# Expert tiles of half width: one product for the high and low rows side by side, sums on VectorE, one weight part split by GpSimd

## What was changed

In the narrow visits the high and low remainders of the rows lie side by side in one tile. One matmul of 256 columns multiplies the high weights by both, and a second one of 128 columns adds the low weights by the high rows: 16 matmuls in an up half in place of 24. VectorE adds the two 128-column halves with a reduction from PSUM into the tile that ScalarE's gelu then reads. For the second W1 part of a narrow visit GpSimd does the subtraction in place of VectorE, one visit ahead in its own order, behind the gathers and ahead of the scatter. Full visits compute as before.

```diff
--- before.py
+++ after.py
@@ -1948,8 +1948,7 @@
         wh = M7.ring("wh", 3, [128, 1024], FR)
         hh = M7.ring("hh", 2, [128, 4, TS], FR)
         hl = M7.ring("hl", 2, [128, 4, TS], FR)
-        xh = M7.ring("xh", 2, [128, 2, TS], FR)
-        xl = M7.ring("xl", 2, [128, 2, TS], FR)
+        xhl = M7.ring("xhl", 2, [128, 2, 2, TS], FR)
         gl = M7.ring("gl", 3, [128, 2, TS])
         wl = M7.ring("wl", 3, [128, 1024], FR)
         y1 = M7.ring("y1", 2, [128, 2, D])
@@ -1959,7 +1958,7 @@
         b2_ld = ring("tile_b2_loaded", 4)
         w2_ld = ring("tile_w2_loaded", 3)
         sy_st = sig("tile_y_added")
-        pe_t, v_t, a_t = sig("pe_tile"), sig("dve_tile"), sig("act_tile")
+        pe_t, v_t, a_t, g_t = sig("pe_tile"), sig("dve_tile"), sig("act_tile"), sig("pool_tile")
         ab4 = in_turn(banks[1:4])
         UNITS = []
         for i in range(VISITS):
@@ -1996,19 +1995,27 @@
                 n = UNIT[i, 1, half]
                 vh, vl = (t[n % 3][:, :].rearrange("p (k f) -> p k f", k=2) for t in (wh, wl))
                 for q_ in range(2):
-                    bank, was = ab4.take((i, half, q_), a_t, "gelu", i, half, q_)
+                    reader = (a_t, "gelu") if width(i) == TS else (v_t, "sum")
+                    bank, was = ab4.take((i, half, q_), *reader, i, half, q_)
                     if was:
                         pe.wait_ge(*was)
                     if q_ == 0:
-                        pe.wait_ge(*v_t.of("w", n))
+                        pe.wait_ge(*(g_t if by_pool(n) else v_t).of("w", n))
                         if half == 0:
                             pe.wait_ge(*v_t.of("xl", i))
                     for c in range(2):
                         fs = slice(128 * (2 * q_ + c), 128 * (2 * q_ + c) + 128)
+                        x, o = xhl[i % 2], bank[:, TS * c:TS * c + TS]
+                        if width(i) < TS:
+                            both, first = o.rearrange("p (l t) -> p l t", l=2), bank[:, TS * c:TS * c + width(i)]
+                            for k in range(2):
+                                pe.matmul(both, vh[:, k, fs], x[:, k, :, 0:width(i)], start=k == 0, stop=False)
+                                ins = pe.matmul(first, vl[:, k, fs], x[:, k, 0, 0:width(i)], start=False, stop=k == 1)
+                            continue
                         m = 0
-                        for ww, xx in ((vh, xh), (vh, xl), (vl, xh)):
+                        for ww, l in ((vh, 0), (vh, 1), (vl, 0)):
                             for k in range(2):
-                                ins = pe.matmul(bank[:, TS * c:TS * c + width(i)], ww[:, k, fs], xx[i % 2][:, k, 0:width(i)], start=m == 0, stop=m == 5)
+                                ins = pe.matmul(o, ww[:, k, fs], x[:, k, l, :], start=m == 0, stop=m == 5)
                                 m += 1
                     ins.then_inc(*pe_t.up("up", i, half, q_))
 
@@ -2041,6 +2048,10 @@
                 else:
                     down(i, half)
 
+        def by_pool(n):
+            i, kind, half = UNITS[n]
+            return (kind, half) == (1, 1) and width(i) < TS
+
         def freed(n):
             i, kind, half = UNITS[n]
             return ("up", i, half, 1) if kind == 1 else ("dn", i, half)
@@ -2066,6 +2077,8 @@
 
             def w_low(n):
                 i, kind, half = UNITS[n]
+                if by_pool(n):
+                    return
                 if n >= 3:
                     v.wait_ge(*pe_t.of(*freed(n - 3)))
                 src = w1_src(expert(i), half) if kind == 1 else w2_src(i, half)
@@ -2080,7 +2093,7 @@
             def x_low(i):
                 v.wait_ge(*a_t.of("xh", i))
                 w = slice(0, width(i))
-                v.tensor_tensor(xl[i % 2][:, :, w], banks[0].t[:, :].rearrange("p (k t) -> p k t", k=2)[:, :, w], xh[i % 2][:, :, w],
+                v.tensor_tensor(xhl[i % 2][:, :, 1, w], banks[0].t[:, :].rearrange("p (k t) -> p k t", k=2)[:, :, w], xhl[i % 2][:, :, 0, w],
                                 ALU.subtract).then_inc(*v_t.up("xl", i))
 
             w_low(0)
@@ -2090,6 +2103,12 @@
                 if n + 2 < len(UNITS):
                     w_low(n + 2)
                 if kind == 1:
+                    if width(i) < TS:
+                        for q_ in range(2):
+                            v.wait_ge(*pe_t.of("up", i, half, q_))
+                            both = ab4.of(i, half, q_)[:, :].rearrange("p (c l t) -> p c t l", c=2, l=2)
+                            v.tensor_reduce(gl[(2 * (2 * i + half) + q_) % 3][:, :, 0:width(i)], both, AX.X, ALU.add
+                                            ).then_inc(*v_t.up("sum", i, half, q_))
                     for q_ in range(2):
                         v.wait_ge(*a_t.of("hh", i, half, q_))
                         w = slice(0, width(i))
@@ -2134,7 +2153,7 @@
                 a.wait_ge(*pe_t.of("x", i))
                 if i >= 2:
                     a.wait_ge(*pe_t.of("up", i - 2, 1, 1))
-                a.copy(xh[i % 2][:, :, 0:width(i)], banks[0].t[:, :].rearrange("p (k t) -> p k t", k=2)[:, :, 0:width(i)]).then_inc(*a_t.up("xh", i))
+                a.copy(xhl[i % 2][:, :, 0, 0:width(i)], banks[0].t[:, :].rearrange("p (k t) -> p k t", k=2)[:, :, 0:width(i)]).then_inc(*a_t.up("xh", i))
 
             for s in (w1_ld, pad_st, *x3_st, *z_st):
                 a.wait_ge(*s.all())
@@ -2149,7 +2168,7 @@
                     for q_ in range(2):
                         m = 2 * (2 * i + half) + q_
                         g_ = gl[m % 3]
-                        a.wait_ge(*pe_t.of("up", i, half, q_))
+                        a.wait_ge(*(pe_t.of("up", i, half, q_) if width(i) == TS else v_t.of("sum", i, half, q_)))
                         if q_ == 0 and half == 0:
                             a.wait_ge(*b1_ld[i % 6].of(i))
                         if m >= 3:
@@ -2157,7 +2176,8 @@
                             a.wait_ge(*v_t.of("hl", j // 4, j // 2 % 2, j % 2))
                         for c in range(2):
                             cc = 4 * half + 2 * q_ + c
-                            ins = a.activation(g_[:, c, 0:width(i)], ab4.of(i, half, q_)[:, TS * c:TS * c + width(i)], ACT.Gelu, bias=b1c[i % 6][:, cc:cc + 1])
+                            pre = ab4.of(i, half, q_)[:, TS * c:TS * c + TS] if width(i) == TS else g_[:, c, 0:width(i)]
+                            ins = a.activation(g_[:, c, 0:width(i)], pre, ACT.Gelu, bias=b1c[i % 6][:, cc:cc + 1])
                         ins.then_inc(*a_t.up("gelu", i, half, q_))
                         a.wait_ge(*a_t.of("gelu", i, half, q_))
                         if q_ == 0 and i:
@@ -2171,6 +2191,14 @@
 
 
         def pool_stage4(g):
+            def w_low(n):
+                i, kind, half = UNITS[n]
+                if i == FIRST:
+                    g.wait_ge(*v_r3.of("part tiles"))
+                r = g.value_load(te[0:1, 0, ORDER[i]:ORDER[i] + 1], min_val=0, max_val=E1 - 1)
+                g.wait_ge(*a_t.of("w", n))
+                g.tensor_tensor(w_dst(wl[n % 3], kind), w1_src(r, half), w_dst(wh[n % 3], kind), ALU.subtract).then_inc(*g_t.up("w", n))
+
             def gather(i):
                 if i >= 3:
                     g.wait_ge(*pe_t.of("x", i - 3))
@@ -2191,6 +2219,8 @@
                 if 0 <= i - 4 < B:
                     g.dma_start(by_chunk(out[rows(i - 4), :]), bet[:, :].unsqueeze(1).to_broadcast([128, 2, D]), accum_op=ALU.add
                                 ).then_inc(*beta_st.up(i - 4, by=16))
+                if i + 1 < VISITS and by_pool(UNIT[i + 1, 1, 1]):
+                    w_low(UNIT[i + 1, 1, 1])
                 for tt in reversed(blocks(i)):
                     g.wait_ge(*(v_t if tt == blocks(i)[-1] else a_t).of("yw", i))
                     if i and tt == blocks(i)[-1]:
```

## The computation

```python
x = x + mlstm_cell(layernorm(x), ctx, ctx, ...)        # stage 1
x = x + expert_choice_ffn(layernorm(x), ...)           # stages 1 and 2
x = x + causal_attention(layernorm(x), ctx)            # stage 3
# stage 4 and 5, the part that is changed: 2 of 8 experts for each row
logits = jnp.einsum('btd,de->bte', x, Wg) + bg
top2_vals, top2_idx = jax.lax.top_k(logits, 2)
scores = jax.nn.softmax(top2_vals, axis=-1)
combine = jnp.einsum('btk,btke->bte', scores, jax.nn.one_hot(top2_idx, 8))
h = jax.nn.gelu(jnp.einsum('btd,edh->bteh', x, W1) + b1, approximate=False)
y = jnp.einsum('bteh,ehd->bted', h, W2) + b2
out = jnp.einsum('bted,bte->btd', y, combine)
x = layer_norm(x + out, gamma, beta)                   # D = 256, H = 1024, 4096 rows
```

## Baseline

| what | value |
|---|---|
| time, median of 3 | 1301.63 us (1299.57 to 1306.78) |
| profiled execution, its own time | 1300.89 us |
| its span | 1299.1 us |
| TensorE matmul (PE) busy | 1137.9 us, 88% |
| VectorE (DVE) busy | 921.0 us, 71% |
| ScalarE (ACT) busy | 804.9 us, 62% |
| GpSimd (POOL) busy | 648.9 us, 50% |
| granted TensorE clock in stage 4 (about 808 to 1250 us) | 1.00 |

### Profiler output for the unedited kernel

How to read it: one execution, slowest core, us unless ns; L and a number is a source line. 1 busy time by engine, 2 the same in 40 slices (tenths; PEclk the granted TensorE clock), 3 DMA queues, 4 the chain that set the end, 5 groups by cost and what they waited for, 6 DMA issues and landing times.

```text
span 1299.1 us, 24046 instructions
## 1 busy us (share of the span) xinstructions
PE 1137.9 (88%) x8296; PEld 1046.1 (81%) x8296; DVE 921.0 (71%) x1964; ACT 804.9 (62%) x1611; POOL 648.9 (50%) x581
## 2 busy tenths in 40 slices
PE   4779999998879999999979962999999999999950
PEld 2678787877858888888868851999999999999950
DVE  5677887687566666666537755788888878888857
ACT  3666566643235565665527541877888878788836
POOL 2435443443254556665344776355565645445326
PEclk8668999899999999999998765999999999999985
DMA  6544332221344687766656743567777765555539
GB/s 204 201 148 151 135 139 106 75 90 49 130 145 96 180 253 201 193 185 164 148 107 211 226 136 98 155 152 151 176 171 175 169 153 148 144 151 153 141 91 237
DMA packets 145593, 199.35 MB, mean 153 GB/s; under 512 B 29025, under 2 KB 121313, under 8 KB 138433
## 3 DMA queue, kind: packets, MB, share of 16 engines
q1 hardware_dynamic: 109472, 154.53, 36.6%
q0 software_dynamic: 35040, 42.75, 19.2%
q10 hardware_dynamic: 960, 0.54, 0.1%
HBM read 147.24 MB, written 50.53 MB: 152 GB/s over the span
## 4 chain that ended last, share of the span: by engine, by line
PE 72%; DVE 12%; POOL 5%; ACT 5%; issue 4%; DMA 2%; SPq 0%; DVEq 0%; ACTq 0%; POOLq 0%
PE quad L2011 17%; PE pb L2030 15%; PE quad L1200 13%; PE pb L1215 7%; PE quad L298 4%; PE pb L352 4%; PE pb L366 2%; DVE Dm L527 2%; POOL dSL L1882 2%; ACT Dm L839 1%; PE quad L1992 1%; PE pb L264 1%; PE quad L1480 1%; PE pb L1185 1%; PE pb L1518 1%
## 5 line engine op out<-in xcount | busy, mean ns | idle before, releaser
L2198 POOL DMA_INDIRECT dOUT<-y,es x71 | 116.9, 1646 | 197.1 <-DVE y L2109 184.4
L2030 PE MATMUL pb<-wh,hh 128*128 128x256 f32 x568 | 164.2, 289 | 0.3 <-DVE hl L2096 0.2
L2030 PE MATMUL pb<-wh,hl 128*128 128x256 f32 x568 | 160.6, 283 | 0.0
L2030 PE MATMUL pb<-wl,hh 128*128 128x256 f32 x568 | 160.6, 283 | 0.0
L1346 POOL DMA_INDIRECT dACC<-ye,idxJ x64 | 100.2, 1566 | 103.7 <-ACT ye L1310 54.7
L2160 ACT ACTIVATE gl<-quad,b1c 128x256 f32<-128x256 f32 (+1 forms) x312 | 124.5, 450 | 13.7 <-PE quad L2011 11.3
L2011 PE MATMUL quad<-xh,wh 128*128 128x256 f32 (+1 forms) x624 | 125.5, 283 | 1.5 <-DVE xl L2083 1.5
L2011 PE MATMUL quad<-xh,wl 128*128 128x256 f32 (+1 forms) x624 | 125.3, 282 | 0.0
L2011 PE MATMUL quad<-xl,wh 128*128 128x256 f32 (+1 forms) x624 | 125.2, 282 | 0.0
L2078 DVE TENSOR_TENSOR wl<-W,wh 128x1024 fp32r<-128x1024 f32 x78 | 95.2, 1221 | 40.7 <-ACT wh L2131 29.6
L2096 DVE TENSOR_TENSOR hl<-gl,hh 128x512 fp32r<-128x512 f32 (+1 forms) x156 | 98.9, 641 | 28.7 <-ACT hh L2165 26.2
(11 more groups left out here) (290 smaller groups left out, 3297.1 us busy)
## 6 DMA issues: line engine op xcount, KB each, us to landing
w2r<-in_W SPq DMA_DIRECT2D x39, 1024.0 KB, 5.7
MB<-dM SPq DMA_DIRECT2D x16, 1024.0 KB, 5.3
wraw<-in_Wg SPq DMA_DIRECT2D x16, 512.0 KB, 6.7
wraw<-in_Wu SPq DMA_DIRECT2D x16, 512.0 KB, 8.1
wraw<-in_Wd SPq DMA_DIRECT2D x16, 512.0 KB, 5.3
W<-in_W SPq DMA_DIRECT2D x8, 1024.0 KB, 11.2
b2c<-in_b SPq DMA_DIRECT2D x39, 128.0 KB, 3.1
xp<-in_x SPq DMA_DIRECT2D x16, 256.0 KB, 4.8
```

The costliest lines, as they stand in the source:

```text
L2030: ins = pe.matmul(bank.t[:, 0:256], a_[s][:, c, 128 * tt:128 * tt + 128], b_[n % 3][:, 256 * c:256 * c + 256], start=half == 0 and m == 0, ...
L2198: g.indirect_dma_start(out=dOUT[:, :], out_offset=bass.IndirectOffsetOnAxis(ap=es[i % 6][:, tt, 1:2].bitcast(U32), axis=0), in_=y1[i % 2][ ...
```

## Forecast, written ahead of the run

TensorE bounds the stage, but at the seven narrow visits VectorE's 1.3 us of net added work was expected to bind: 2.2 us lost less 0.4 kept, 1.8 a visit, 12.6 for seven, giving 1314 us, range 1296 to 1326.

## On the chip

Slower: a run takes 2.3% more time than it did.

With the change the kernel takes 1334.17 us, median of ten (1330.73 to 1339.24), against 1305.91 us for the kernel before beside it (1299.33 to 1307.83). The ratio is 1.0232, 95% interval 1.0209 to 1.0255: slower by 2.3%, or 28 us between the medians. The profiled execution has a span of 1330.5 us, 31.4 us more than before.

What follows compares the result with a forecast made beforehand.

Steps and rivals of the forecast that it cites:

- The products: Narrow up half on TensorE: 8 wide and 8 narrow products take 1.84 us, 0.79 us less.
- What of it arrives: Down product behind the first up half: it needs VectorE's weight part, so at most 0.4 us of the saving remains.
- The first half: First up half of a narrow visit: sums and their round trip delay preparation of later weights, put at 0.8 us.
- The second half: Down product needing the next W2 part: sums, gelu and rounding delay that part to near 916.7 us, 1.2 us lost.
- The sum: Total over seven narrow visits: 2.2 us lost less 0.4 kept, 1.8 us a visit, 12.6 us in all.
- The strongest way to the other side: VectorE's idle fifth around narrow visits absorbs the sums, both savings count, time 1291 us; faster was given 0.17.
- GpSimd's subtraction: Narrow visits' weight part on GpSimd: 2.7 us long, queued behind two gathers, costing perhaps 0.2 us.

## Afterwards

### Why the direction was right and the size was not

The forecast was 1314 us (1296 to 1326), slower by 0.9%; the kernel takes 1334 us, slower by 2.3%, outside the range.

**The main cause.** The change puts VectorE's sum between TensorE's product and ScalarE's gelu, and both VectorE and ScalarE follow fixed orders. ScalarE's rounding of a later weight part stands behind the gelu that waits for the sum, and VectorE's next weight subtraction stands behind the hidden rows of that gelu. With the products and sums, and VectorE making every weight part, a stretch of four full visits and one narrow takes 61.1 us; with the same sums computed beside and read by nobody 57.8; with no sums 56.1; before the change 56.4. So of the 5.0 us that the sums cost a stretch, 3.3 are the handover and 1.7 VectorE's time. The whole kernel goes from 1302 us to 1336 with the sums and to 1304 without.

**The products.** The forecast was 1.84 us for a half's 16 matmuls, 0.79 less. They ran from 901.44 to 903.24 us, 1.80 us. That step held.

**What of it arrives.** It was said that at most 0.4 us a visit remains, because the down product behind the first half waits for a weight part that VectorE finishes no sooner. That held as a bound. Before, this product began 3.0 us after the visit's start (901.70 to 904.71; the forecast took 904.95 from the chain, which books it later). With the products alone it begins after 2.9, so 0.1 us is kept there, and over the whole stretch 0.3 us of 1.6. VectorE was idle for a sixth of the stretch (busy 46.75 of 56.42 us) and was still the next limit right at this spot.

**The first half, the step that failed.** The delay of later weights by sums and round trip was put at 0.8 us, and with 0.4 kept and 0.2 for GpSimd the full visit's first product was to start 0.6 us late. Before, it started 10.2 us after the narrow visit's (901.70 to 911.90). It now starts after 13.4 us in the first narrow visit and after 12.0 in the fourth, 3.2 and 1.8 us later. The sums' own share shows where VectorE makes every weight part: with the products alone the full visit's first product starts after 9.9 to 10.0 us in these two visits, with sums that nobody reads after 11.1 to 11.2, with the real ones after 13.1. So the delay put at 0.8 us measured 3.16 (9.97 to 13.13 in the first visit): 1.22 for VectorE's time and 1.94 for the handover. The 0.8 us was given without a working, and it left out what stands behind the gelu in ScalarE's order. This is ScalarE in the first narrow visit of the kernel before:

```profile
903.19 0.62 ACT L2160 ACTIVATE gl<-quad,b1c 128x128 f32<-128x128 f32 x2
...
905.98 1.05 ACT L2131 CAST wh<-w2r 128x1024 fp32r<-128x1024 f32 x1
```

and after the change:

```profile
904.94 0.70 ACT L2180 ACTIVATE gl<-gl,b1c 128x128 f32<-128x128 f32 x2 [2.17 <-DVE gl L2110]
...
907.50 1.05 ACT L2150 CAST wh<-w2r 128x1024 fp32r<-128x1024 f32 x1
```

ScalarE idles 2.17 us until the sum, and its rounding of a later weight part, which has nothing to do with the sum, begins 6.06 us after the visit's start in place of 4.28: 1.8 us. From there it passes through VectorE's subtraction, the bias addition that follows it there, ScalarE's scaling of y and the rounding behind that, back to VectorE and to TensorE. In the fourth narrow visit the full visit's product is late by the same 1.8 us. In the first three GpSimd's hold, told below, comes on top: VectorE begins its subtraction of that part 8.7 us after the visit's start in place of 7.25, and the product is 3.2 us late. This path is read from the traces; no run put the rounding ahead of the gelu, or the sums ahead of the weight subtractions. Where VectorE also made the part that GpSimd has here, the same rounding began 7.2 us after the start, one subtraction later still, and the stretch took 61.1 us.

**The second half.** The forecast was 1.2 us lost at the down product that needs the third W2 part. It and the full visit's first product stood 3.3 us apart before (911.90 to 915.21) and 5.2 apart after (914.85 to 920.01): 1.8 us lost. Right mechanism, a third too small. With sums that nobody reads they stand 3.7 apart, so here too most of it is the handover.

**GpSimd.** Its subtraction was put at 2.7 us and its cost at 0.2 us. It takes 2.42 us, or 2.97 us where it is issued behind the beta transfer, so its length was near. Missed was that VectorE's subtraction of one SBUF tile from another does not end before GpSimd's does: a 128x256 subtraction of 0.42 us took up to 3.13, and in the last narrow visit one of 1024 columns took 3.45 us beside GpSimd's 2.40, in place of 1.23:

```profile
1267.30 3.45 DVE L2091 TENSOR_TENSOR wl<-w2r,wh 128x1024 fp32r<-128x1024 f32 x1
```

```profile
1267.27 2.40 POOL L2200 TENSOR_TENSOR wl<-W,wh 128x1024 fp32r<-128x1024 f32 x1 [1.30 <-ACT wh L2150]
```

The Trainium skill says so on the page SBUF — State Buffer, section "Who interferes with whom": a VectorE instruction with two SBUF inputs contends with a GpSimd instruction that reads SBUF, not with one that only writes it, and the port pair they share is an exclusive lock. The traces agree: with GpSimd filling the same tile, so writing and not reading, the small subtractions took 0.425 us on average in place of 0.857.

How much it costs in the end is another matter. The hold was taken for the main cause once the trace was seen, and the runs refused that: with it gone because GpSimd fills the tile in place of subtracting, a stretch shortens by 1.4 us in the first three and 0.1 in the last three, since ScalarE's late rounding stands right behind it. With the 2.6 us behind the last narrow visit's start that is 7.2 of the 31.7 us. Against VectorE making the part itself, GpSimd's help gains 1.1 us a stretch in the last three and loses 0.3 in the first three. Moved to GpSimd alone, with neither the wide products nor the sums, it costs 4.6 and 1.5 us a stretch, and the kernel takes 1325.2 us.

**The sum.** The forecast of 1.8 us for each of seven visits, 12.6 us, became 5.0 (three), 3.6 (three) and 5.9 (the last): 31.7 us by the profile. The last visit was priced like the others. There TensorE waits once 3.1 us for the weight part of the held subtraction above, and once 3.5 us for hidden rows, as its chain of sums, gelu and rounding has no full visit's work beneath it. With GpSimd filling in place of subtracting, 3.3 of the 5.9 us remain.

The strongest way to the other side, that VectorE's idle time would absorb the sums, is refused even by the sums that nobody reads, which cost 1.7 us a stretch.

### What to carry to other kernels

When an operation is put between a producer and a consumer, price the handover in both engines' orders: what stands ahead of the new operation in its engine, and what stands behind the consumer's wait in the other. Here the weight rounding behind a delayed gelu mattered more than the 0.68 us of a sum. And ask for a saving of TensorE time what would bind next at that very spot: 1.6 us saved gave 0.3, though VectorE was idle for a sixth of the stretch. GpSimd's subtraction, which reads SBUF, did not run beside VectorE's subtractions of two SBUF tiles, so it relieved VectorE only of what went beyond that hold: at best 1.1 us a stretch.

### What was not expected of the hardware

- Subtractions of two SBUF tiles on VectorE took 3.13, 3.88 and 3.45 us in place of 0.42, 0.42 and 1.23 when GpSimd's subtraction ran, and two that can be told apart ended 0.3 us (128x256) and 1.1 us (128x1024) behind its end, most of what they take by themselves.
- GpSimd's 128x1024 subtraction took 2.97 us directly behind the issue of a transfer and 2.42 otherwise. Its rows overlap by 0.6 us with the transfer's in the first case, so the instruction itself may be no slower; this was not tried by itself.
- Of TensorE's fp32r matmuls in these chains, each with other weights than the one before, one of 128 columns took 0.110 us and one of 256 columns 0.120. Halving the columns saved 8%, and pairing two narrow ones brought an up half from 2.63 us to 1.80.
